# A mixture-of-experts tile loop: weight addresses through a byte view, output rows finished on ScalarE

### What does this kernel compute?

```python
x = _layernorm(x + self_attention(x))            # 8 heads, over 64 positions
x = _layernorm(x + cross_attention(x, ctx))      # 16 heads
# the part that the change acts on: 8192 tokens, D = 128, E = 8 experts, DFF = 512, 2 experts a token
logits = jnp.einsum('btd,ed->bte', x, Wr)
probs = jax.nn.softmax(logits, axis=-1)
topk_vals, topk_idx = jax.lax.top_k(probs, 2)
gate = one_hot(topk_idx) weighted by topk_vals / topk_vals.sum(-1)
h = jax.nn.silu(jnp.einsum('btd,efd->btef', x, W1))
y = jnp.einsum('btef,edf->bted', h, W2)
x = _layernorm(x + jnp.einsum('bte,bted->btd', gate, y))
# _layernorm(x) = (x - mean) / sqrt(var + 1e-5)
```

### What was edited?

The weights of `W12` are addressed through a view in bytes (`W8`), and `weights` works out all addresses of one expert's matrix for a tile ahead of the matmuls that use them: 8 for `up`, twice 8 for `down`, ahead of its waits. The base that `offsets` gives is in bytes. GpSimd's four `tensor_scalar` that finished a group's rows become ScalarE activations (`Identity`, scale the reciprocal deviation, bias minus the mean times it), one pair of rows after tile 0 and one after tile 3 of a turn; VectorE negates the mean and GpSimd multiplies it by the reciprocal deviation. `take` writes its sum to buffers of its own (`xa`) and stands ahead of the output transfers, and VectorE's first `mix` reads from there.

```diff
--- before.py
+++ after.py
@@ -172,12 +172,15 @@
         Xw = X[:].rearrange("p t d -> p (t d)")
         zr = [Xw[:, n * GTOK:(n + 1) * GTOK].rearrange("p (t d) -> p t d", t=4) for n in range(2)]
         zo = [Xw[:, 2 * GTOK + n * D:2 * GTOK + (n + 1) * D] for n in range(4)]
+        xa = [Xw[:, (6 + n) * GTOK:(7 + n) * GTOK].rearrange("p (t d) -> p t d", t=4) for n in range(2)]
         row = [Xw[:, 3 * GTOK + n * 4 * RW:3 * GTOK + (n + 1) * 4 * RW] for n in range(2)]
         row16 = [v.bitcast(F16).rearrange("p (t c) -> p t c", c=ROW) for v in row]
         row_gate = [v.rearrange("p (t c) -> p t c", c=RW)[:, :, D:D + 2] for v in row]
         row_token = [v.bitcast(U32).rearrange("p (t c) -> p t c", c=RW)[:, :, D + 2] for v in row]
         held = sb("held", [P, 2, 4], U32)
         dest = sb("dest", [P, 4], U32)
+        mneg = sb("mneg", [P, 4], F32)
+        nmr = sb("nmr", [P, 4], F32)
 
         kzh, kzl = ([XTa[:, n * 4 * GTOK:(n + 1) * 4 * GTOK].rearrange("p (b c s) -> p b c s", b=GB, c=4) for n in (m, m + 1)]
                     for m in (0, 2))
@@ -206,8 +209,8 @@
         r_sub, r_ex, r_mk, r_m, r_rank, r_ov, r_nt, r_pos, r_lot, r_word, r_tab, r_id, cleared = (sem(n) for n in (
             "r_sub r_ex r_mk r_m r_rank r_ov r_nt r_pos r_lot r_word r_tab r_id cleared".split()))
         sent = [sem(f"sent{n}") for n in range(NT // SEG)]
-        f_h, f_si, f_s, f_sl, f_y, f_xs, f_id, f_a, f_z, f_st, f_ag, f_rs, f_fin, f_go = (sem(n) for n in (
-            "f_h f_si f_s f_sl f_y f_xs f_id f_a f_z f_st f_ag f_rs f_fin f_go".split()))
+        f_h, f_si, f_s, f_sl, f_y, f_xs, f_id, f_a, f_z, f_st, f_ag, f_mv, f_rs, f_nm, f_fin, f_go = (sem(n) for n in (
+            "f_h f_si f_s f_sl f_y f_xs f_id f_a f_z f_st f_ag f_mv f_rs f_nm f_fin f_go".split()))
         ld_t = [sem(f"ld_t{n}") for n in range(4)]
         ld_r = [sem(f"ld_r{n}") for n in range(2)]
         put = [sem(f"put{n}") for n in range(4)]
@@ -401,27 +404,28 @@
             def take(j, i):
 
                 wait_apart(pool, ld_r[i], 8 * (j - i) + 16, pool_ready, POOL_READY)
-                nc.gpsimd.tensor_tensor(zr[i], row16[i][:, :, 0:D], row16[i][:, :, D:2 * D], ALU.add).then_inc(f_xs, 1)
+                nc.gpsimd.tensor_tensor(xa[i], row16[i][:, :, 0:D], row16[i][:, :, D:2 * D], ALU.add).then_inc(f_xs, 1)
                 nc.gpsimd.tensor_copy(held[:, i, :], row_token[i]).then_inc(f_id, 1)
 
             def give(j, i, more):
-                inv_std(j, f_ag, 2 * G, f_rs)
+                inv_std(j, f_mv, 2 * G, f_rs)
                 wait_apart(pool, f_rs, j + 1, pool_ready, POOL_READY)
-                for k in range(4):
-                    if not first_group(j):
+                nc.gpsimd.tensor_tensor(nmr[:], mneg[:], rstd[:], ALU.mult).then_inc(f_nm, 1)
+                if not first_group(j):
+                    for k in range(4):
                         wait_apart(pool, put[k], 16 * j, pool_ready, POOL_READY)
-                    nc.gpsimd.tensor_scalar(zo[k], zr[i][:, k, :], mv[:, k, 0:1], rstd[:, k:k + 1], ALU.subtract, ALU.mult).then_inc(f_fin, 1)
                 wait_apart(pool, f_id, j + 1, pool_ready, POOL_READY)
                 nc.gpsimd.tensor_copy(dest[:], held[:, i, :]).then_inc(f_go, 1)
-                wait_apart(pool, f_fin, 4 * j + 8, pool_ready, POOL_READY)
                 wait_apart(pool, f_go, j + 1, pool_ready, POOL_READY)
+                if more:
+                    take(j + 2, i)
                 for k in range(4):
+                    if k % 2 == 0:
+                        wait_apart(pool, f_fin, 2 * j + k // 2 + 2, pool_ready, POOL_READY)
                     nc.gpsimd.indirect_dma_start(out=out_rows, out_offset=bass.IndirectOffsetOnAxis(ap=dest[:, k:k + 1], axis=0), in_=zo[k],
                                                  in_offset=None, bounds_check=TOK - 1, oob_is_err=False).then_inc(put[k], 16)
-                if more:
-                    take(j + 2, i)
-
-            nc.gpsimd.memset(dest[:], 0).then_inc(f_fin, 4)
+
+            nc.gpsimd.memset(dest[:], 0).then_inc(f_fin, 1)
             take(0, 0)
             take(1, 1)
             give(0, 0, True)
@@ -648,6 +652,7 @@
             pe.wait_ge(r_lot, 1)
             nc.tensor.matmul(bank[5][0:1, 0:NJ], lot[:, 0:1], place[:, 0:NJ], start=True, stop=True).then_inc(r_word, 1)
 
+            W8 = W12[:].bitcast(U8)
             H, Y = bank[0:4], bank[4:8]
             pairs = pe.alloc_register("pairs")
 
@@ -658,33 +663,40 @@
                 return pe.snap(pairs, min_val=0, max_val=E ** 8 - 1)
 
             def offsets(word, k):
-                return [pe.snap(word // E ** (2 * k + 1 - e) % E * (2 * DFF)) for e in range(2)]
+                return [pe.snap(word // E ** (2 * k + 1 - e) % E * (4 * DFF)) for e in range(2)]
+
+            def weights(at, stationary):
+                v = [W8[:, bass.ds(at + 2 * P * n, 2 * P)].bitcast(F16) for n in range(2 * FC)]
+                for ap in v:
+                    pe.lower_ap(ap, for_matmul_weights=stationary)
+                return [v[2 * f:2 * f + 2] for f in range(FC)]
 
             def up(q, e, base):
                 r = slice(q % 2 * P, q % 2 * P + P)
+                w1 = weights(base[e], True)
                 for f in range(FC):
-                    w = base[e] + f * 2 * P
-                    m = three(H[(2 * q + e) % 4][:, f * P:(f + 1) * P], (W1[:, bass.ds(w, P)], W1[:, bass.ds(w + P, P)]),
+                    m = three(H[(2 * q + e) % 4][:, f * P:(f + 1) * P], w1[f],
                               (xt[q // 2][:, 0, r], xt[q // 2][:, 1, r]), start=f == 0, skip_group_check=True)
                 if e == 1:
                     m.then_inc(f_h, 1)
 
             def down(i, q, base):
                 y = Y[q % 4]
+                w2 = [weights(base[e] + 4 * E * DFF, False) for e in range(2)]
                 pe.wait_ge(f_si, i + 1)
                 if not (isinstance(i, int) and i < 4):
                     pe.wait_ge(f_z, i - 3)
                 for e in range(2):
                     for f in range(FC):
-                        c, w = slice((FC * e + f) * P, (FC * e + f + 1) * P), base[e] + f * 2 * P
+                        c = slice((FC * e + f) * P, (FC * e + f + 1) * P)
                         for l in range(2):
-                            nc.tensor.matmul(y[:, e * P:(e + 1) * P], sh[q % 2][:, c], W2[:, bass.ds(w + l * P, P)],
+                            nc.tensor.matmul(y[:, e * P:(e + 1) * P], sh[q % 2][:, c], w2[e][f][l],
                                              start=e == 0 and f == 0 and l == 0, stop=False, skip_group_check=True)
                 pe.wait_ge(f_sl, i + 1)
                 for e in range(2):
                     for f in range(FC):
-                        c, w = slice((FC * e + f) * P, (FC * e + f + 1) * P), base[e] + f * 2 * P
-                        m = nc.tensor.matmul(y[:, e * P:(e + 1) * P], sl[q % 2][:, c], W2[:, bass.ds(w, P)],
+                        c = slice((FC * e + f) * P, (FC * e + f + 1) * P)
+                        m = nc.tensor.matmul(y[:, e * P:(e + 1) * P], sl[q % 2][:, c], w2[e][f][0],
                                              start=False, stop=e == 1 and f == FC - 1, skip_group_check=True)
                 m.then_inc(f_y, 1)
 
@@ -826,17 +838,37 @@
             act.wait_ge(r_sub, 1)
             nc.scalar.activation(prob, lg, ACT.Exp).then_inc(r_ex, 1)
 
-            def four(j):
+            def out_fin(j, half, pair):
+
+                if pair == 0:
+                    act.wait_ge(f_nm, j + 1)
+                for k in (2 * pair, 2 * pair + 1):
+                    if not first_group(j):
+                        act.wait_ge(put[k], 16 * j)
+                    m = nc.scalar.activation(zo[k], zr[half][:, k, :], ACT.Identity, bias=nmr[:, k:k + 1], scale=rstd[:, k:k + 1])
+                m.then_inc(f_fin, 1)
+
+            def turn(j, half):
                 for k in range(4):
                     n = k % 2
                     h = psum[:, n * 1024:(n + 1) * 1024]
                     act.wait_ge(f_h, 4 * j + k + 1)
                     nc.scalar.activation(sh[n][:], h, ACT.Silu, scale=IWS).then_inc(f_si, 1)
                     nc.scalar.activation(s32[n], h, ACT.Silu, scale=IWS).then_inc(f_s, 1)
-
-            four(0)
-            with act.Fori(1, NJ) as j:
-                four(j)
+                    if k == 0 and not (isinstance(j, int) and j < 2):
+                        out_fin(j - 2, half, 1)
+                    if k == 3 and not first_group(j):
+                        out_fin(j - 1, 1 - half, 0)
+
+            turn(0, 0)
+            turn(1, 1)
+            with act.Fori(1, (NJ - 1) // 2) as j:
+                turn(2 * j, 0)
+                turn(2 * j + 1, 1)
+            turn(NJ - 1, 0)
+            out_fin(NJ - 2, 1, 1)
+            out_fin(NJ - 1, 0, 0)
+            out_fin(NJ - 1, 0, 1)
 
 
         @block.vector
@@ -1095,9 +1127,9 @@
                     dve.wait_ge(f_y, i + 1)
                 else:
```

(11 more changed lines are left out.)

### What did one profiled run look like?

The page is one execution under the profiler, slowest core; times in us unless marked ns, Lnnn a source line. Parts: engine busy times, 40 slices in busy tenths (PEclk is TensorE's granted clock), DMA queues, the critical chain, the costliest instruction groups (busy, mean ns, idle before and its releaser), DMA issues.

```text
span 1373.6 us, 32898 instructions
## 1 busy us (share of the span) xinstructions
PE 1078.5 (79%) x11050; PEld 908.3 (66%) x11051; DVE 834.5 (61%) x2478; ACT 679.0 (49%) x1100; POOL 492.4 (36%) x588
## 2 busy tenths in 40 slices
PE   4888888884999999999997410089999999999992
PEld 2677777773887888888876300067777777777771
DVE  3688888875788888888886650034444444434441
ACT  3666666653776776767763400033344333433340
POOL 3132333332001010010002427716555655666554
PEclk8998889986999999999997555589999898999986
DMA  6900000000100000000000001121111111111100
GB/s 183 185 17 15 15 15 15 15 8 11 20 11 21 10 10 19 10 16 13 0 1 1 1 18 54 54 53 34 42 36 44 32 38 37 43 32 39 37 18 0
DMA packets 91571, 42.01 MB, mean 31 GB/s; under 512 B 46146, under 2 KB 87372, under 8 KB 91524
## 3 DMA queue, kind: packets, MB, share of 16 engines
q1 hardware_dynamic: 86532, 32.83, 11.2%
q0 software_dynamic: 4992, 8.54, 1.9%
HBM read 20.57 MB, written 16.57 MB: 27 GB/s over the span
## 4 chain that ended last, share of the span: by engine, by line
PE 48%; issue 26%; DVE 14%; ACT 9%; POOL 1%; DVEq 0%; another core or an unknown queue 0%; DMA 0%; SPq 0%; ACTq 0%; POOLq 0%
PE psum L681 13%; PE psum L442 9%; PE psum L444 7%; PE psum L443 6%; PE psum L687 3%; ACT XTa L754 3%; PE psum L544 3%; DVE at L923 3%; DVE X L1000 3%; DVE mx L907 2%; ACT qz L754 2%; PE psum L530 2%; PE psum L521 2%; ACT vz_self L763 1%; DVE st L990 1%
## 5 line engine op out<-in xcount | busy, mean ns | idle before, releaser
L1090 DVE TENSOR_TENSOR qkl<-pr,qkh 128x1024 f16<-128x1024 f32 x46 | 62.1, 1349 | 220.9 <-ACT pr L835 215.3
L834 ACT ACTIVATE qkh<-psum 128x1024 f16<-128x1024 f32 x46 | 47.1, 1023 | 268.8 <-PE psum L444 197.2
L442 PE MATMUL psum<-XTa,qz 128*128 128x128 f16 x768 | 146.2, 226 | 37.7 <-ACT XTa L754 37.7
L923 DVE TENSOR_TENSOR at<-psum,rc 64x32 f32<-64x32 f32 (+1 forms) x768 | 153.5, 200 | 14.4
L442 PE MATMUL psum<-cth,W 128*128 128x128 f16 x384 | 86.8, 238 | 85.5 <-DMA cth<-xd 85.4
L768 ACT ACTIVATE pr<-psum 128x512 f32<-128x512 f32 x192 | 114.0, 594 | 79.5 <-PE psum L521 78.4
L334 POOL TENSOR_SCALAR ve<-mv 128x4 f32<-128x4 f32 x55 | 12.9, 234 | 389.6 <-DVE mv L994 244.7
L907 DVE TENSOR_REDUCE mx<-psum 128x8 bf16<-128x512 f32 x192 | 132.9, 692 | 29.4 <-PE psum L444 23.8
L444 PE MATMUL psum<-XTa,qz 128*128 128x128 f16 x768 | 146.8, 227 | 0.0
L443 PE MATMUL psum<-XTa,qz 128*128 128x128 f16 x768 | 146.6, 226 | 0.0
L772 ACT ACTIVATE pt<-psum 128x512 f32<-128x512 f32 x192 | 113.2, 590 | 59.9 <-PE psum L530 59.5
(11 more groups left out here) (196 smaller groups left out, 3246.4 us busy)
## 6 DMA issues: line engine op xcount, KB each, us to landing
xd<-blank SPq DMA_DIRECT2D x1, 6072.0 KB, 35.2
X<-xd SPq DMA_DIRECT2D x23, 264.0 KB, 3.1
X<-x_dram SPq DMA_DIRECT2D x16, 256.0 KB, 2.8
wst<-w_dram SPq DMA_DIRECT2D x16, 256.0 KB, 2.7
cin<-ctx_in_dram SPq DMA_DIRECT2D x16, 256.0 KB, 2.9
out_dram<-X,dest POOLq DMA_INDIRECT x92, 2.2
mraw<-mask_dram SPq DMA_DIRECT2D x32, 32.0 KB, 2.6
xd<-XTa,pos POOLq DMA_INDIRECT x64, 2.3
```

The costliest lines, as they stand in the source:

```text
L442: nc.tensor.matmul(out_, lh, rh, start=start, stop=False, **kw)
L923: m = nc.vector.tensor_tensor(dst, src, r, ALU.mult)
L1090: nc.vector.tensor_tensor(sl[q % 2][:], s32[q % 2], sh[q % 2][:], ALU.subtract).then_inc(f_sl, 1)
```

### How long did it take before?

| what | value |
|---|---|
| median of 3 runs | 1373.03 us (1371.04 to 1374.77) |
| the profiled execution's own time | 1375.59 us |
| its span | 1373.6 us |
| PE busy, share of the span | 1078.5 us (79%) |
| PEld busy | 908.3 us (66%) |
| DVE busy | 834.5 us (61%) |
| ACT busy | 679.0 us (49%) |
| POOL busy | 492.4 us (36%) |
| "issue" in the chain of waits | 26% of the span |

### What did the forecast say?

The prediction took the tile loop as bound by TensorE's sequencer working out weight addresses, 4.86 us a tile. From 1373 us it took 133 us (1.45 us a tile, 92 tiles) and 3 us of tail: 1237 us, range 1185 to 1315 us.

### Faster or slower?

Faster: a run takes 11.6% less time than it did.

The changed kernel takes 1213.49 us (median of 4 runs, 1212.48 to 1214.07) where the kernel before takes 1372.38 us beside it: a ratio of 0.884, 95% interval 0.8824 to 0.8855, or 159 us less. The forecast was 1237 us.

What follows compares the result with a forecast made beforehand.

Steps and rivals of the forecast that it cites:

- The loop is bound by TensorE's own work on addresses: Tile loop: TensorE's sequencer working out 32 new addresses a tile takes some 4.1 of the 4.86 us.
- Matmuls whose addresses are at hand start 0.076 us apart: Tile loop: TensorE's arithmetic alone, 8 matmuls in 0.61 us, would need 3.7 us for a tile's 48 matmuls.
- The forecast of about 3.4 us a tile: Tile loop: the new time of a tile, down from 4.86 us, with ScalarE and VectorE both staying under it.
- The byte view takes away about half of an address: TensorE's weight addresses: dropping the scaling from elements to bytes halves 4.1 us a tile, a saving of 2.0 us.
- side remark: TensorE in the tile loop: addresses worked out together also pass while queued matmuls or semaphores hold the engine; no size given.
- Some of the saving stays exposed: Tile loop: of 2.0 us saved on addresses, 1.45 us a tile is taken, 133 us over 92 tiles.
- The second part only makes that possible: Tile loop: GpSimd loses four 1.03 us row operations in every four tiles, worth nothing at 4.86 us a tile.
- ScalarE's new activation takes 0.25 us a tile: Tile loop: ScalarE gains one 128-column activation a tile, estimated at 0.25 us beside 2.04 us.
- VectorE's subtraction of 1.29 us is unchanged: Tile loop: VectorE's subtraction keeps its 1.29 us and stays under the new 3.4 us a tile.
- The tail gains 3 us: Tail: about 3 us less, as four GpSimd rows become short activations.
- The way to end slower: Tile loop: address block delays matmuls, ScalarE's rows wait for output transfers and hold back SiLUs; 1391 us; slower 0.04.

### Why was the prediction right, and where it was not?

The prediction gave 1237 us (1185 to 1315) and the time is 1213.49 us. Its reading of what bound the loop was right; its account of why the change would help was not, and the closeness of the number is in part luck. The main cause of the outcome is that TensorE's matmuls no longer wait for weight addresses which are worked out in between them. Before, 32 register instructions a tile stood between matmuls; the trace shows 4.90 us a tile, and matmuls on new addresses 0.124 us apart. After, 9 a tile stand ahead of blocks of matmuls, which start 0.056 us apart, and the tile takes 3.19 us. The counts are of the compiled loop. Of the 163.4 us between the profiled spans, 157.6 us are the loop. With TensorE's address part alone the kernel took 1280.5 us; with the other part alone (output rows finished on ScalarE, incoming halves summed early into a buffer apart) it took 1365.7 us, against 1373 us.

- *The loop is bound by TensorE's own work on addresses, at about 0.13 us for each new one.* Right: 0.124 us from start to start, at a granted clock of 1.00, with no other engine named as waited for. The reading rested on the distance between starts of matmuls with and without a new address. The Trainium skill, Perfetto Trace Analysis, section "Sequencer Loop", has the engine's sequencer read one instruction after another, push engine instructions into a queue, and execute control instructions itself. This trace agrees: the 16 matmuls on new addresses took 1.99 us before and 0.90 us after the register instructions had left their place between them.
- *Matmuls whose addresses are at hand start 0.076 us apart, so 48 would take 3.7 us.* Wrong. The eight matmuls take 0.61 us up to the end of the last one, whose own duration is 0.22 us; their starts are 0.056 us apart, and 48 take 2.7 us. The forecast of about 3.4 us a tile lay below the 3.7 us that the prediction had just given as TensorE's own work, so its terms didn't fit together; the measured 3.19 us lies below them too.
- *The byte view takes away about half of an address.* Wrong, and it was the step that the gain was derived from. With the byte view and the addresses apart, two thirds of the operations of an address are gone, but there is still one instruction in front of each matmul on a new address; the kernel took 1325.3 us, 40 us less than with the old view and the same rest (1365.7 us). With the old view and the addresses together it took 1264.7 us, 101 us less than 1365.7 us. An operation costs some 6 ns; an instruction less between the matmuls gave some 77 ns in this pair, and 49 ns in the pair with the byte view (1325.3 against 1213.5 us). What the gain hangs on is that addresses worked out side by side are joined into few instructions and stand ahead of the matmuls; which of these two counts for more was not tried. The prediction had this as a side remark (addresses worked out together pass while queued matmuls or semaphores hold the engine) and gave it no term.
- *Some of the saving stays exposed, so 1.45 us a tile, 133 us.* Small in size: 1.71 us a tile, 157.6 us, and this term makes the forecast's miss of 24 us. That it came so near is luck: it was taken, without a row for the share that stays exposed, from a halving which by itself gave 0.39 us a tile (from 4.83 to 4.44 us).
- *The second part only makes that possible; at 4.86 us a tile it is worth nothing but 3 us of the tail.* Right in the main: alone it gave 7.8 us. Between the profiled executions the tail gave 3.2 us and the loop 6.9 us, mostly in five tiles that had taken 5.8 us and now took 4.6 us, for a reason that no row shows. But it was put down to GpSimd's load only, and much of it is order. With the address part alone, VectorE waited 86.5 us in the loop for GpSimd's sum of the next rows, queued behind four row operations and four transfers, in a ring of 14.2 us for four tiles (VectorE's statistics release GpSimd, and GpSimd's sum, last in its queue, releases VectorE). Summing early into a buffer apart, rows still on GpSimd, gave back 25 us; moving the rows to ScalarE, the sum still late, 49 us; both 67 us. So of the 159 us, 67 us need the second part. Neither the prediction nor this sum had the granted clock in it: with the address part alone TensorE waited about 5 us at a time for this ring, and the clock was at 0.50 for 42 us, nearly all behind or inside such waits, against 3.4 us with the whole change; some 22 of the 67 us are put down to it, an estimate from 23 turns of 14.2 us against a loop of 348.4 us.
- *ScalarE's new activation takes 0.25 us a tile.* It takes 0.50 us by the mean of its group. Two SiLUs of 1.02 us and this are 2.5 us, still under the tile's 3.19 us, so it cost nothing that shows.
- *VectorE's subtraction of 1.29 us is unchanged.* Not quite: over all tiles its mean is 1.38 us. Once in four tiles it takes 1.94 us, beside GpSimd's early sum.
- *The tail gains 3 us.* It gained 2.3 us.
- *The way to end slower, addresses as a block that delays the first matmul, and ScalarE's rows holding back the SiLUs.* It did not come. ScalarE's row activations waited 6.9 us in all for GpSimd, all of it behind the loop, and none of it for a transfer.

What holds the tile at 3.19 us is not settled. Matmuls at 0.056 us would take 2.7 us a tile. In the steady part of the loop three tiles of four take 2.7 to 3.0 us and the third tile of each group takes 4.2 us, so most of the excess lies there. In it a SiLU starts about 2 us after the matmuls that it needs, with no releaser that the profile can name (47.8 us in 19 waits), and TensorE then waits for VectorE's subtraction (some 21 us over the loop). Behind just these matmuls TensorE's program reads the next table word into its register (`load_word`); no run moved that, so whether it is the cause stays open.

### What carries over to other kernels?

Where an operand's address comes from a register, look at the distance between the starts of neighbouring instructions, with and without a new address, before believing a busy share: here TensorE read 93% busy with a third of its time to be had. Then work the addresses out side by side ahead of the instructions that use them, so that they are joined into few, and count the register instructions in the compiled loop; the number of arithmetic operations in them matters much less. When the engine that set the pace gets faster, follow each ring of semaphores through the slower engines, and put what the next group waits for ahead of transfers that nobody waits for.

### What did the runs show of the hardware that was not expected?

A register instruction with one operation in front of each matmul costs nearly as much as one with three: 0.114 us against 0.124 us from one matmul start to the next, where a matmul without one starts after 0.056 us.

VectorE's subtraction is slower beside GpSimd's sum. In the trace after, once in four tiles it takes 1.94 us where the one before it takes 1.23 us, and GpSimd's two small copies take 1.10 and 0.90 us in the mean, where they took 0.42 and 0.18 us before. The timeline after, VectorE:

```profile
1057.14 1.23 DVE L1122 TENSOR_TENSOR qkl<-pr,qkh 128x1024 f16<-128x1024 f32 x1 [1.95 <-ACT pr L857]
...
1059.00 1.94 DVE L1122 TENSOR_TENSOR xtl<-xs,xth 128x1024 f16<-128x1024 f32 x1
```

and GpSimd in the same stretch:

```profile
1058.70 1.15 POOL L407 TENSOR_TENSOR X<-X 128x512 f32<-128x512 f16 x1 [0.29 <-POOL dest L418]
1059.80 1.19 POOL L408 COPY held<-X 128x4 uint32<-128x4 uint32 x1
```

With the sum late, the same subtraction takes 1.23 us in the mean and the copy 0.24 us. The Trainium skill, SBUF — State Buffer, section "SBUF: two separate sides", says that a VectorE instruction with two operands in SBUF and a GpSimd instruction that reads SBUF take the shared ports in turn, each for a whole instruction. The trace agrees in kind: the subtraction, which has two such operands, is longer by 0.71 us where it starts inside the 1.15 us sum, and the copy behind the sum ends as the subtraction does (1060.99 and 1060.94 us).

In these runs TensorE's granted clock fell to 0.50 for a while both with long waits and without them, and where register instructions set the pace it cost nothing that shows. With the address part alone eight of nine stretches at 0.50 come with waits of about 5 us, and matmuls in them start 0.105 us apart. In the trace before there are 18 such stretches in the loop with no gap between matmul starts above 1.4 us ahead of them, and with the old addresses and the rows on ScalarE the groups of four tiles with such a stretch took 19.40 us against 19.35 us without.
